# The queries' inverse norm as the scale of the exponential, in the 64-token attention of a hybrid network

## The chip, the cores and the metric

The kernel runs on one Trainium2 chip, on all 8 of its NeuronCores at once. Each core takes one of the 8 sequences of 512 tokens, and no core talks to another. The metric is device time in microseconds, of the slowest core. Engines are named as in the profile: PE is TensorE, PEld its weight loads, DVE is VectorE, ACT is ScalarE, POOL is GpSimd.

## What is computed

Eight blocks follow one another, each on `x` of 512 x 128 values a core, each with a layer norm ahead and a residual sum behind. The two `ffn` blocks at places 2 and 4 are the ones that matter here. Each has two layers, so four such layers run in all, and the attention in a layer is this (from the reference, cut):

```python
HEADS, DIM_HEAD, WINDOW = 8, 64, 64
def l2norm(t):
    return t / jnp.clip(jnp.linalg.norm(t, axis=-1, keepdims=True), 1e-12)
...
q = l2norm(q) * qs
k = l2norm(k) * ksc
q, k = rotary_xpos(q, k)
o = local_attention(q, k, v)
...
# inside local_attention
bq = q.reshape(b, h, w, WINDOW, d) * QK_SCALE
...
sim = jnp.einsum('bhwid,bhwjd->bhwij', bq, bk)
sim = jnp.where(mask, -jnp.finfo(sim.dtype).max, sim)
attn = jax.nn.softmax(sim, axis=-1)
out = jnp.einsum('bhwij,bhwjd->bhwid', attn, bv)
```

The inverse norm of a query is one number for each token and head, so it is a factor of a whole row of `sim`.

## The kernel before

The program is a list of stages, each with one instruction stream for each engine. The four layers are four runs of the class `Window`. In a layer the 512 tokens are four tiles `j` of 128 tokens (one token a partition), and two buffers `b = j % 2` alternate. Each engine goes through its own fixed list of steps, `WINDOW_ORDER`, written out by hand as "step tile"; an engine runs its steps strictly in that order, and every step waits (`done`) for semaphores of the steps that it needs. The steps that matter, for one tile:

- `project` and `project_v` (PE) make q, k and v; `raw` and `values` (ACT) copy them out of PSUM, and `raw` squares q and k.
- `square_sum` (DVE) sums the squares to 16 values a token (8 heads of q, 8 of k), at `SQUARE`; `root` (ACT, lines 731 and 733) makes a first guess of the inverse root by a logarithm and an exponential at `NORM`, and `norm` (DVE) refines it in three small instructions (lines 621, 623, 625).
- `parts` and `q_turn` (DVE) apply the rotary turn to q; `k_parts` (POOL) does so for k.
- `norm` then multiplies q (line 628) and k (line 630) by their inverse norms, 512 values a partition each.
- `turn_over` (PE, lines 816 and 820) transposes q and k, 128 x 128 a pair of heads; `keep_q` (DVE, line 635) and `keep_k` (ACT, line 737) copy the results out.
- `compare` (PE, lines 830 and 836) writes the mask and then q times k into two PSUM banks: even heads in one, odd heads in the other, 128 keys a head. `head_place(h)` says at which of the 8 places of the two banks head `h` stands.
- `max` (DVE, line 640) takes the negated row maximum of all 8 places in one instruction; `exp` (ACT, line 744) runs 8 exponentials of 128 x 128, each with its row maximum as the bias, a column of values read by address, and with a row sum (`accum_out`, which the profile shows as a second instruction, ACTIVATION_READ_ACCUMULATOR).
- `scale` (DVE, lines 645 and 647) divides by the sum, `turn_p` (PE, 843) transposes, `keep_low` (DVE, 652) and `keep_high` (ACT, 751) copy, `mix` (PE, 853) multiplies with v, `keep_o` (ACT, 756) copies, `out` (PE, 860) projects, and `add` (DVE, 656) adds to the stream. The gated feed-forward half (`shift`, `moments`, `h_norm`, `affine`, `gates`, `gelu`, `glu`, `down`, `h_add`) follows in the same lists, between the last attention steps.

The lists around the change, of the second half of a layer's attention:

```python
"scalar": "... raw 2, values 1, keep_k 1, exp 0, values 2, root 2, raw 3, keep_high 0, exp 1, keep_k 2, "
          "keep_o 0, values 3, root 3, keep_high 1, keep_o 1, exp 2, keep_k 3, keep_high 2, exp 3, keep_o 2, gelu 0, ..."
"vector": "... norm 1, parts 2, max 0, q_turn 2, keep_q 1, square_sum 2, scale 0, max 1, norm 2, keep_low 0, parts 3, keep_q 2, q_turn 3, "
          "scale 1, square_sum 3, add 0, keep_low 1, norm 3, max 2, keep_q 3, moments 0, add 1, scale 2, h_norm 0, max 3, ..."
```

Of the kernel before, what the change touches and what calls it, by code (L numbers as in the profile page):

```python
# [14 lines left out]
ALU = mybir.AluOpType  # L15
ACT = mybir.ActivationFunctionType
# [13 lines left out]
WIN_H, WIN_D, WINDOW, DEPTH = 8, 64, 64, 2  # L30
# [90 lines left out]
def hybrid_layers(nc, t, out):  # L121
    ctx = ExitStack()
    with ctx:
# [68 lines left out]
        def bank(s, k):  # L192
            return P[:, BANKS * s + k, :]

        def heads(ap, n):
            return ap.rearrange("p (h d) -> p h d", h=n)

        def over(ap, n, size):

            return ap.unsqueeze(2).broadcast_to([128, n, size])  # L200
# [22 lines left out]
        def stat(s, a, n=1):  # L223

            return small[:, s, a:a + n]
# [21 lines left out]
        signals = {}  # L247
# [65 lines left out]
        class Delta(Stage):  # L313
# [11 lines left out]
            def done(self, eng, signal, j, level=0):  # L325
                self.waits(eng)(signal, delta_place[signal, level, j])
# [227 lines left out]
            "pool": "k_parts 0, k_parts 1, k_parts 2, k_parts 3, ones 0, h_root 0, h_root 1, h_root 2, h_root 3"}  # L554
        KEYS = 2 * WINDOW
        window_counts = {k: TILES for k in (
            "projected", "k_projected", "v_projected", "q_raw", "k_raw", "v_kept", "squared", "sum_kept", "q_parts", "q_turned", "k_parts", "k_turned", "floored", "log", "guess", "root", "root_error", "norm", "q_normed", "k_normed", "qk_transposed", "q_kept", "k_kept", "similar", "max", "exp", "reciprocal", "scaled", "p_transposed", "p_low_kept", "p_high_kept", "mixed", "o_kept", "out", "added",
            "shifted", "h_stats", "h_mean", "h_var", "h_root", "h_normed", "h_turned", "fed", "gated", "gelu", "glued", "down", "h_added")} | {"cleared": 1, "ones": 1}
        wcv = carve([("raw", 2 * 1024), ("q", 2 * 512), ("k", 2 * 512), ("t", 512), ("tk", 512), ("sq", 1024), ("qT", 2 * 512), ("kT", 4 * (WINDOW + N)),
                     ("v", TILES * 512), ("vb", TILES * 512), ("p", 2 * 1024), ("pT", 2 * 1024), ("oT", 2 * 512)])  # L560
        two = lambda name, b, n=512: wcv(0, name)[:, n * b:n * b + n]
# [9 lines left out]
        SQUARE, MAX, Z, RZ, NORM, ROOT = 32, 64, 80, 96, 112, 144  # L571

        def head_place(h):

            return 4 * (h % 2) + h // 2

        class Window(Stage):
# [18 lines left out]
            def vector(self, eng, run, base):  # L596
# [20 lines left out]
                def norm(j, b, done):  # L617

                    square, guess, root = (stat(0, at + 16 * b, 16) for at in (SQUARE, NORM, ROOT))
                    done("guess", j)  # L620
                    eng.tensor_tensor(root, guess, guess, ALU.mult).then_inc(signals["root"], 1)
                    done("root", j)
                    eng.scalar_tensor_tensor(out=root, in0=root, scalar=-0.5 * RS_IN * RS_OUT, in1=square, op0=ALU.mult, op1=ALU.mult).then_inc(signals["root_error"], 1)
                    done("root_error", j)
                    eng.scalar_tensor_tensor(out=guess, in0=root, scalar=1.5 * RS_OUT, in1=guess, op0=ALU.add, op1=ALU.mult).then_inc(signals["norm"], 1)
                    done("norm", j)
                    done("q_turned", j)
                    eng.tensor_tensor(heads(two("q", b), 8), heads(two("q", b), 8), over(stat(0, NORM + 16 * b, 8), 8, WIN_D), ALU.mult).then_inc(signals["q_normed"], 1)
                    done("k_turned", j)
                    eng.tensor_tensor(heads(two("k", b), 8), heads(two("k", b), 8), over(stat(0, NORM + 16 * b + 8, 8), 8, WIN_D), ALU.mult).then_inc(signals["k_normed"], 1)  # L630

# [5 lines left out]
                def maximum(j, b, done):  # L637
                    done("similar", j)
                    done("exp", j - 2)
                    eng.tensor_reduce(stat(0, MAX + 8 * b, 8), P[:, 4 + 2 * b:6 + 2 * b, :].rearrange("p k (h c) -> p (k h) c", h=4), AX.X, ALU.max, negate=True)\  # L640
                        .then_inc(signals["max"], 1)

                def scale(j, b, done):
                    done("exp", j)
                    eng.reciprocal(stat(0, RZ + 8 * b, 8), stat(0, Z + 8 * b, 8)).then_inc(signals["reciprocal"], 1)
                    done("reciprocal", j)
                    eng.tensor_tensor(heads(two("p", b, 1024), 8), heads(two("p", b, 1024), 8), over(stat(0, RZ + 8 * b, 8), 8, KEYS), ALU.mult).then_inc(signals["scaled"], 1)
# [44 lines left out]
                def h_add(j, b, done):  # L692
# [5 lines left out]
                self.in_order(eng, base, WINDOW_ORDER["vector"], {  # L698
                    "moments": moments, "h_norm": h_norm, "affine": affine, "glu": glu, "h_add": h_add,
                    "parts": parts, "square_sum": square_sum, "q_turn": q_turn, "norm": norm, "keep_q": keep_q, "max": maximum, "scale": scale,  # L700
                    "keep_low": keep_low, "add": add}, state_turns(eng) if (run, self.depth) == (0, 0) else iter(()))
                if not self.last:
# [3 lines left out]
            def scalar(self, eng, run, base):  # L706
# [19 lines left out]

                def root(j, b, done):
                    done("floored", j)
                    done("q_normed", j - 2)
                    done("k_normed", j - 2)  # L730
                    eng.activation(stat(0, NORM + 16 * b, 16), stat(0, SQUARE + 16 * b, 16), ACT.Ln, scale=RS_IN).then_inc(signals["log"], 1)
                    done("log", j)
                    eng.activation(stat(0, NORM + 16 * b, 16), stat(0, NORM + 16 * b, 16), ACT.Exp, scale=-0.5).then_inc(signals["guess"], 1)
# [3 lines left out]
                    eng.activation(heads(wcv(0, "kT"), 4)[:, :, WINDOW + T * j:WINDOW + T * j + T], heads(bank(0, 2), 4), ACT.Copy).then_inc(signals["k_kept"], 1)  # L737

                def exponentials(j, b, done):
                    done("max", j)  # L740
                    done("p_transposed", j - 2)
                    done("reciprocal", j - 2)
                    for h in range(WIN_H):
                        ins = eng.activation(two("p", b, 1024)[:, KEYS * h:KEYS * h + KEYS], bank(0, 4 + 2 * b + h // 4)[:, KEYS * (h % 4):KEYS * (h % 4) + KEYS],  # L744
                                             ACT.Exp, bias=stat(0, MAX + 8 * b + h), accum_out=stat(0, Z + 8 * b + h))
                    ins.then_inc(signals["exp"], 1)

                def keep_high(j, b, done):
# [49 lines left out]
            def tensor(self, eng, run, base):  # L798
# [11 lines left out]
                    eng.matmul(bank(0, 2), feedT[:, 0, T * j:T * j + T], wqkv[:, self.depth, 1024:1536], start=True, stop=True).then_inc(signals["v_projected"], 1)  # L810

                def turn_over(j, b, done):
                    done("q_normed", j)
                    done("q_kept", j - 1)
                    for n in range(4):
                        eng.transpose(bank(0, 3)[:, 128 * n:128 * n + 128], two("q", b)[:, 128 * n:128 * n + 128], eye)
                    done("k_normed", j)
                    done("v_kept", j)
                    for n in range(4):
                        ins = eng.transpose(bank(0, 2)[:, 128 * n:128 * n + 128], two("k", b)[:, 128 * n:128 * n + 128], eye)  # L820
                    ins.then_inc(signals["qk_transposed"], 1)
# [1220 lines left out]
```

## Time and profile before

| | |
|---|---|
| median of 3 runs | 821.8 us (815.2 to 832.8) |
| the profiled execution, its time | 825.79 us |
| its span (first to last instruction), slowest core 0 | 824.0 us, mean granted clock 0.733 |
| spans of the other cores | 809.0 to 821.1 us |
| PE busy | 553.7 us (67%) |
| DVE busy | 542.5 us (66%) |
| ACT busy | 310.4 us (38%) |
| POOL busy | 181.3 us (22%) |

All views below are of core 0 of one profiled execution. Busy shares are averages over stages that differ; the four layers take a good third of the span. A timeline row gives the start and the length of a piece of work, and in brackets the idle time of its engine just before it with the engine and line that ended this idle time.

### The profile page before, as it was taken

What the parts mean: (1) busy time and instruction counts of PE and PEld (TensorE: products, weight loads), DVE (VectorE), ACT (ScalarE), POOL (GpSimd) and SP (SyncE); (2) the same over time, 40 slices, a digit from 0 to 9 for tenths busy, and PEclk for the clock granted to TensorE, in tenths of its full rate; (3) what the DMA queues carried; (4) which work ended last, traced back from release to release, by engine and by line L of the source; (5) the groups of instructions that cost most, each with busy time, mean ns of one, the idle gap of its engine ahead of it and who ended that gap; (6) DMA issues with size and microseconds to landing.
All of it is one profiled execution on the core that took longest, in us unless ns stands there. A gap on an engine that the chain in (4) does not pass through costs nothing. (4 is left out here: it accounts for less than half of the span.)

```text
span 824.0 us, 19029 instructions; the slowest of 8 cores (809.0 to 824.0 us)
## 1 busy us (share of the span) xinstructions
PE 553.7 (67%) x7836; PEld 419.7 (51%) x7836; DVE 542.5 (66%) x1487; ACT 310.4 (38%) x835; POOL 181.3 (22%) x190
## 2 busy tenths in 40 slices
PE   3899757886778466685676699956355655446164
PEld 2799724682468133572365446744255645445033
DVE  4896569966985439866986647648758713311787
ACT  2232237433644024743652556633014332111130
POOL 3473253104310125204311000000013220221100
PEclk9899766777777558998899759986567655555565
DMA  8530000000000000000000000000000000000000
GB/s 211 136 97 2 0 1 0 2 1 0 1 2 1 0 0 1 1 2 0 1 3 1 1 1 2 1 1 0 0 1 2 3 5 5 4 4 5 0 1 13
DMA packets 12605, 10.55 MB, mean 13 GB/s; under 512 B 6519, under 2 KB 11238, under 8 KB 12390
## 3 DMA queue, kind: packets, MB, share of 16 engines
q1 hardware_dynamic: 12518, 9.33, 4.3%
q8 instruction: 62, 1.02, 0.5%
q14 instruction: 25, 0.20, 0.1%
HBM read 9.06 MB, written 0.26 MB: 11 GB/s over the span
## 5 line engine op out<-in xcount | busy, mean ns | idle before, releaser
L1740 PE MATMUL P<-arena 32*32 32x17 f32 x3840 | 63.6, 207 | 46.9 <-issue 46.9
L1740 PEld LDWEIGHTS P<-arena 32*32 32x32 f32 x3840 | 59.2, 146 | 49.9 <-issue 49.9
L474 PE MATMUL P<-arena 128*128 128x128 f32 (+1 forms) x448 | 53.5, 277 | 4.9 <-issue 3.1
L474 PEld LDWEIGHTS P<-arena 128*128 128x128 f32 x448 | 51.7, 192 | 6.7 <-issue 4.7
L231 POOL TENSOR_TENSOR small<-small,minus_half 128x4 f32<-128x4 f32 x11 | 11.1, 1009 | 198.2 <-DVE small L942 190.0
L1683 ACT ACTIVATE arena<-P 128x136 f32<-128x136 f32 x60 | 17.2, 287 | 97.6 <-PE P L1740 97.6
L744 ACT ACTIVATE arena<-P,small 128x128 f32<-128x128 f32 x128 | 44.9, 381 | 4.1 <-DVE small L640 3.8
L460 POOL TENSOR_TENSOR arena<-arena,masks 128x512 f32<-128x512 f32 x24 | 31.6, 1325 | 27.9 <-PE P L474 21.5
L1256 ACT ACTIVATE arena<-P,small 128x128 f32<-128x128 f32 (+3 forms) x64 | 30.1, 524 | 20.2 <-DVE small L1183 20.2
L1046 PE MATMUL P<-masks,arena 128*128 128x128 f32 x40 | 10.8, 422 | 39.8 <-DVE arena L948 16.0
L609 DVE TENSOR_REDUCE small<-arena 128x16 f32<-128x1024 f32 x16 | 19.4, 1211 | 22.2 <-ACT arena L717 22.2
L883 PE MATMUL P<-feedT,w 128*128 128x128 f32 (+1 forms) x192 | 30.6, 320 | 5.1 <-DVE feedT L680 5.1
L1720 PE MATMUL P<-feedT,gwa 128*128 128x128 f32 x136 | 25.0, 369 | 11.5 <-DVE arena L1610 10.9
L795 POOL TENSOR_TENSOR small<-small,minus_half 128x1 f32<-128x1 f32 x16 | 9.0, 562 | 106.8 <-DVE small L665 106.8
L1189 DVE COPY arena<-P 128x128 f32<-128x128 f32 (+3 forms) x32 | 15.7, 492 | 24.8 <-PE P L1326 24.7
L1340 PE MATMUL P<-arena 128*32 128x128 f32 x320 | 31.5, 298 | 0.0
L803 PE MATMUL P<-wqkv,feedT 128*128 128x512 f32 x32 | 22.6, 794 | 12.2 <-DVE feedT L1003 6.3
L883 PEld LDWEIGHTS P<-feedT,w 128*128 128x128 f32 (+1 forms) x192 | 26.8, 211 | 7.5 <-DVE feedT L680 7.3
L1720 PEld LDWEIGHTS P<-feedT,gwa 128*128 128x128 f32 x136 | 24.2, 281 | 12.3 <-DVE arena L1610 11.3
L1595 POOL TENSOR_TENSOR arena<-arena 128x2176 f32<-128x2176 f32 x3 | 13.3, 4441 | 77.9 <-DVE arena L1645 77.9
L779 POOL TENSOR_TENSOR arena<-arena,turnt 128x256 f32<-128x256 f32 x16 | 14.4, 900 | 71.7 <-ACT arena L713 71.1
L710 ACT ACTIVATE arena<-P 128x512 f32<-128x512 f32 x16 | 9.4, 586 | 54.5 <-PE P L803 54.5
(321 smaller groups left out, 1570.4 us busy)
## 6 DMA issues: line engine op xcount, KB each, us to landing
wqkv<-in_L_ffn_wqkv SPq DMA_DIRECT2D x1, 1536.0 KB
gwa<-in_gates_a SPq DMA_DIRECT2D x1, 1088.0 KB, 5.4
turnt<-in_rope SPq DMA_DIRECT2D x2, 512.0 KB, 5.9
masks<-in_masks SPq DMA_DIRECT2D x1, 960.0 KB, 7.0
w<-in_L_ffn_w SPq DMA_DIRECT2D x1, 682.0 KB
wwo<-in_L_ffn_wo SPq DMA_DIRECT2D x1, 512.0 KB
fw<-in_routed_w SPq DMA_DIRECT2D x1, 320.0 KB
x<-in_x SPq DMA_DIRECT2D x1, 256.0 KB, 3.2
```

The lines of the kernel that those rows point to most:

```text
L460: eng.tensor_tensor(heads(dcv(j, "off"), 4), heads(dcv(j, "AT"), 4), each(masks[:, M_OFF + level, :], 4), ALU.mult).then_inc(signals["off" ...
L474: ins = eng.matmul(out_[:, n * h:n * h + n], lhs[:, 128 * h:128 * h + 128], rhs[:, n * h:n * h + n], start=True, stop=True)
L609: eng.tensor_reduce(stat(0, SQUARE + 16 * b, 16), heads(wcv(0, "sq"), 16), AX.X, ALU.add).then_inc(signals["sum_kept"], 1)
L744: ins = eng.activation(two("p", b, 1024)[:, KEYS * h:KEYS * h + KEYS], bank(0, 4 + 2 * b + h // 4)[:, KEYS * (h % 4):KEYS * (h % 4) + KEYS ...
L803: eng.matmul(bank(0, 0), tokens, w(0), start=True, stop=True).then_inc(signals["projected"], 1)
L883: ins = eng.matmul(to[0:n, 128 * c:128 * c + 128], w1[:, self.depth, HID * half + lo:HID * half + lo + n], feedT[:, 0, T * j:T * j + T], s ...
L1189: eng.tensor_copy(c_pT[:, n % 2, 0, 0:keys], P[:, 2 * s, 0:keys]).then_inc(signals["p_even_kept"], 1)
L1256: ins = eng.activation(c_p[:, s, h, 0:keys], P[:, 2 * s + h, 0:keys], ACT.Exp, bias=stat(0, CMAX + 2 * s + h))
L1340: ins = eng.matmul(P[rows, 6 + j % 2, T * (head // 4):T * (head // 4) + T], c_v[:, k, head, :], c_pT[:, n % 2, h, T * k:T * k + T], start= ...
L1683: eng.activation(g_prefix[:, blocks_of(j), place, :], product, ACT.Copy).then_inc(signals["prefix_kept"], 1)
L1720: ins = eng.matmul(all_logits[:, c], gwa[:, ROWS * c:ROWS * c + ROWS] if c < CELL else gwv[:, :], tokens, start=True, stop=True)
L1740: ins = eng.matmul(bank_[rows, b], g_turned[rows, g % TURNED_SLOTS, at, place - 1], g_prefix[rows, TILE_BLOCKS * j + b, place - 1], start= ...
```

## The change

The queries are no longer multiplied by their inverse norm. The scores are then too large by a factor per row, and the factor enters at the exponential, as its `scale`, again a column read by address. Since the bias is the negated row maximum of the scores, a new small DVE instruction (line 641 after the change, signal `max_scaled`) multiplies the 8 maxima by the 8 inverse norms, in the order of `head_place`. The 8 exponentials now take the heads in the order 0 to 7 and read the banks in turn, where before they read the places in their order. The steps' lists are not changed.

```diff
@@ norm (DVE)
                     done("norm", j)
-                    done("q_turned", j)
-                    eng.tensor_tensor(heads(two("q", b), 8), heads(two("q", b), 8), over(stat(0, NORM + 16 * b, 8), 8, WIN_D), ALU.mult).then_inc(signals["q_normed"], 1)
                     done("k_turned", j)
@@ maximum (DVE)
                         .then_inc(signals["max"], 1)
+                    done("max", j)
+                    eng.tensor_tensor(stat(0, MAX + 8 * b, 8).rearrange("p (e n) -> p e n", e=2), stat(0, MAX + 8 * b, 8).rearrange("p (e n) -> p e n", e=2),
+                                      stat(0, NORM + 16 * b, 8).rearrange("p (n e) -> p e n", e=2), ALU.mult).then_inc(signals["max_scaled"], 1)
@@ root (ACT)
-                    done("q_normed", j - 2)
+                    done("exp", j - 2)
@@ exponentials (ACT)
-                    done("max", j)
+                    done("max_scaled", j)
...
                     for h in range(WIN_H):
-                        ins = eng.activation(two("p", b, 1024)[:, KEYS * h:KEYS * h + KEYS], bank(0, 4 + 2 * b + h // 4)[:, KEYS * (h % 4):KEYS * (h % 4) + KEYS],
-                                             ACT.Exp, bias=stat(0, MAX + 8 * b + h), accum_out=stat(0, Z + 8 * b + h))
+                        place = head_place(h)
+                        ins = eng.activation(two("p", b, 1024)[:, KEYS * place:KEYS * place + KEYS], bank(0, 4 + 2 * b + h % 2)[:, KEYS * (h // 2):KEYS * (h // 2) + KEYS],
+                                             ACT.Exp, bias=stat(0, MAX + 8 * b + place), scale=stat(0, NORM + 16 * b + h), accum_out=stat(0, Z + 8 * b + place))
@@ turn_over (PE)
-                    done("q_normed", j)
+                    done("q_turned", j)
```

On DVE, in layer 2 from `norm 1` to `scale 0`; 628 multiplies q and 630 k before, and 640 is the row maximum. Before:

```order
L628 TENSOR_TENSOR arena<-arena,small 128x512 [waits q_turned,norm]
L630 TENSOR_TENSOR arena<-arena,small 128x512 [waits k_turned]
L602 TENSOR_TENSOR arena<-arena,turnt 128x8x32 [waits q_turned,qk_transposed,q_raw]
L603 TENSOR_TENSOR arena<-arena,turnt 128x8x32
L604 TENSOR_TENSOR arena<-arena,turnt 128x512
L640 TENSOR_REDUCE small<-P 128x8 [waits similar]
L615 TENSOR_TENSOR arena<-arena 128x512 [waits q_parts]
L635 COPY arena<-P 128x512 [waits qk_transposed]
```

The same place now, where 628 multiplies k, 638 is the maximum and 641 the new multiplication:

```order
L628 TENSOR_TENSOR arena<-arena,small 128x512 [waits k_turned,norm]
L602 TENSOR_TENSOR arena<-arena,turnt 128x8x32 [waits q_turned,qk_transposed,q_raw]
L603 TENSOR_TENSOR arena<-arena,turnt 128x8x32
L604 TENSOR_TENSOR arena<-arena,turnt 128x512
L638 TENSOR_REDUCE small<-P 128x8 [waits similar]
L641 TENSOR_TENSOR small<-small 128x8 [waits max]
L615 TENSOR_TENSOR arena<-arena 128x512 [waits q_parts]
L633 COPY arena<-P 128x512 [waits qk_transposed]
```

One instruction of 512 values a partition is gone from each `norm`, and one of 8 values stands behind each maximum, ahead of whatever DVE does next.

On ACT, at `exp 0` and `root 2` of the same layer. Before:

```order
L744 ACTIVATE arena,small<-P,small 128x128 [waits max]
L744 ACTIVATE arena,small<-P,small 128x128 x7
L721 ACTIVATE arena<-P 128x512 [waits v_projected]
L724 ACTIVATE arena<-P 64x512
L725 ACTIVATE arena<-P 64x512
L731 ACTIVATE small<-small 128x16 [waits k_normed,q_normed,floored]
```

And now:

```order
L746 ACTIVATE arena,small<-P,small 128x128 [waits max_scaled]
L746 ACTIVATE arena,small<-P,small 128x128 x7
L722 ACTIVATE arena<-P 128x512 [waits v_projected]
L725 ACTIVATE arena<-P 64x512
L726 ACTIVATE arena<-P 64x512
L732 ACTIVATE small<-small 128x16 [waits k_normed,exp,floored]
```

Nothing has changed its place; the exponentials wait for the new product, and `root` for the exponentials two tiles back, which stand ahead of it in ACT's own list.

## Rows read from the trace of the kernel before

**Rows 1.** Busy time by stretch, layers 1 to 4: stretch, length, PE, PEld, DVE, ACT, POOL, PEclk.

```profile
107.90:188.20 80.30, 61.40 (x474) 44.48 (x474) 64.58 (x156) 40.30 (x121) 21.77 (x24) 0.72 0.00 1
191.10:270.20 79.10, 61.63 (x474) 43.40 (x474) 57.59 (x115) 40.08 (x121) 22.18 (x24) 0.73 0.00 1
301.10:373.40 72.30, 52.47 (x474) 36.65 (x474) 56.36 (x112) 40.18 (x121) 22.21 (x24) 0.90 0.00 1
376.50:449.40 72.90, 52.17 (x474) 36.48 (x474) 57.21 (x115) 38.90 (x120) 22.19 (x24) 0.90 0.00 1
```

**Rows 2.** One line's instructions, whole span: count, shortest/median/longest ns.

```profile
L628 DVE TENSOR_TENSOR arena<-arena,small x16: 691/693/1644, 121.5 to 420.0; 128x512 f32<-128x512 f32 x16
...
L645 DVE RECIPROCAL small<-small x16: 186/203/204, 137.7 to 432.0; 128x8 f32<-128x8 f32 x16
...
L621 DVE TENSOR_TENSOR small<-small x16: 163/166/1227, 119.9 to 419.3; 128x16 f32<-128x16 f32 x16
```

**Rows 3.** Timeline of DVE, layer 2, `norm 1` to `scale 0`.

```profile
212.59 0.69 DVE L628 TENSOR_TENSOR arena<-arena,small 128x512 f32<-128x512 f32 x1
213.20 1.76 DVE L630 TENSOR_TENSOR arena<-arena,small 128x512 f32<-128x512 f32 x1
...
216.15 1.21 DVE L640 TENSOR_REDUCE small<-P 128x8 f32<-128x1024 f32 x1
...
220.33 0.20 DVE L645 RECIPROCAL small<-small 128x8 f32<-128x8 f32 x1 [0.43 <-ACT arena L744]
220.56 1.23 DVE L647 TENSOR_TENSOR arena<-arena,small 128x1024 f32<-128x1024 f32 x1
```

**Rows 4.** Timeline of ACT, layer 2: first of `exp 0`, what follows it, what follows `exp 1`.

```profile
217.40 0.37 ACT L744 ACTIVATE arena<-P,small 128x128 f32<-128x128 f32 x1 [1.00 <-DVE small L640]
...
220.15 0.64 ACT L721 ACTIVATE arena<-P 128x512 f32<-128x512 f32 x1
...
227.66 0.65 ACT L737 ACTIVATE arena<-P 128x512 f32<-128x512 f32 x1
```

**Rows 5.** Timeline of ACT, other stages: 128x128 with and without a column operand.

```profile
18.91 1.14 ACT L423 ACTIVATE arena<-P,masks 128x128 f32<-128x128 f32 x4
...
456.53 0.28 ACT L1235 ACTIVATE arena<-P 128x128 f32<-128x128 f32 x1 [9.62 <-PE P L1299]
456.70 0.27 ACT L1236 ACTIVATE arena<-P 128x128 f32<-128x128 f32 x1
...
553.04 0.29 ACT L1017 ACTIVATE arena<-arena 128x128 f32<-128x128 f32 x1
...
553.33 0.29 ACT L1017 ACTIVATE arena<-arena 128x128 f32<-128x128 f32 x1
```

**Rows 6.** Timeline of DVE and PE, layer 2: `scale 1`, and `compare 2` behind `add 0`.

```profile
230.44 0.19 DVE L645 RECIPROCAL small<-small 128x8 f32<-128x8 f32 x1
...
233.56 0.99 PE L830 MATMUL P<-window_mask,eye_bf 128*128 128x512 bf16 x2 [0.35 <-DVE hs L656]
```

**Rows 7.** Timeline of ACT, layer 2: `keep_o 1`, which `exp 2` follows.

```profile
238.01 0.60 ACT L756 ACTIVATE arena<-P 128x512 f32<-128x512 f32 x1 [3.80 <-PE P L853]
```

**Rows 8.** Timeline of layer 3, `max 2` to `scale 3`.

```profile
345.79 1.22 DVE L640 TENSOR_REDUCE small<-P 128x8 f32<-128x1024 f32 x1
...
347.04 0.37 ACT L744 ACTIVATE arena<-P,small 128x128 f32<-128x128 f32 x1
...
350.53 0.59 PE L830 MATMUL P<-window_mask,eye_bf 128*128 128x512 bf16 x2 [2.04 <-ACT arena L737]
...
352.22 1.23 DVE L640 TENSOR_REDUCE small<-P 128x8 f32<-128x1024 f32 x1 [0.30 <-PE P L836]
...
353.22 0.60 ACT L751 ACTIVATE arena<-P 128x512 f32<-128x512 f32 x1 [2.79 <-PE P L843]
...
353.71 0.36 ACT L744 ACTIVATE arena<-P,small 128x128 f32<-128x128 f32 x1
...
356.64 0.20 DVE L645 RECIPROCAL small<-small 128x8 f32<-128x8 f32 x1 [0.66 <-ACT arena L744]
```

More of the change, by code:

```diff
@@ L556, in hybrid_layers @@
         window_counts = {k: TILES for k in (
-            "projected", "k_projected", "v_projected", "q_raw", "k_raw", "v_kept", "squared", "sum_kept", "q_parts", "q_turned", "k_parts", "k_turned", "floored", "log", "guess", "root", "root_error", "norm", "q_normed", "k_normed", "qk_transposed", "q_kept", "k_kept", "similar", "max", "exp", "reciprocal", "scaled", "p_transposed", "p_low_kept", "p_high_kept", "mixed", "o_kept", "out", "added",
+            "projected", "k_projected", "v_projected", "q_raw", "k_raw", "v_kept", "squared", "sum_kept", "q_parts", "q_turned", "k_parts", "k_turned", "floored", "log", "guess", "root", "root_error", "norm", "k_normed", "qk_transposed", "q_kept", "k_kept", "similar", "max", "max_scaled", "exp", "reciprocal", "scaled", "p_transposed", "p_low_kept", "p_high_kept", "mixed", "o_kept", "out", "added",
             "shifted", "h_stats", "h_mean", "h_var", "h_root", "h_normed", "h_turned", "fed", "gated", "gelu", "glued", "down", "h_added")} | {"cleared": 1, "ones": 1}
```

## The prediction

> **What bounds the kernel now.** I read the spans of the cores first. The slowest core is core 0 with 824.0 us (the table above); its execution took 825.8 us by the clock outside, 1.8 us more than its span and 4.0 us (0.5%) more than the median of 821.8 us. So what I add up below is made against 825.8 us and then laid on the median.
>
> Second, the busy time by stretch. The four layers of 64-token attention last 80.3, 79.1, 72.3 and 72.9 us, 304.6 us together, and nothing outside them is touched by the change [rows 1]. In each of them DVE and PE are busy for some 52 to 65 us, ACT for 40. No engine is full over a whole layer, so a layer is bounded by a chain that changes engines, and what a shorter instruction is worth depends on which wait ends last at its place. The last two layers have a granted clock of 0.90 and are 6.5 us shorter than the second, which has 0.73 and the same work (79.1 against the mean of 72.3 and 72.9); this is the price of TensorE's clock in one layer, and I come back to it.
>
> Third, the timeline of a layer. Until `scale 0` DVE runs without a gap: from `norm 0` on the queue of DVE is what everything waits for. At `scale 0` it first stands still, 0.43 us, for the exponentials of tile 0 [rows 3]. These began when the maximum was there, after ACT had idled 1.00 us for it [rows 4]. From there DVE is full again up to `add 0`, which releases `compare 2` on PE [rows 6]; after that the chain is latency: `max 2`, `exp 2`, `keep_k 3`, `compare 3`, `turn_p 2`, `keep_high 2`, `exp 3`, `scale 3` [rows 8], and `turn_p 3` and the feed-forward half behind it. The same waits stand at the same places in all four layers; where they differ I say so.
>
> **The change part by part.**
>
> *Taken away: the multiplication of q.* 16 instructions of 128x512, a median of 0.69 us each [rows 2]. They overlap their neighbours: the one at 212.59 is followed by the next start at 213.20, so one takes 0.61 us out of DVE's queue [rows 3]. All 16 would be 9.8 us, and that is the ceiling of a gain if DVE's queue set the end everywhere. It doesn't: `norm 3` stands behind `add 0`, and DVE then waits for `compare 2`, so the fourth instruction of each layer was covered and saves nothing. Three of four count.
>
> *Also taken away: the wait of the q transposes for the norm.* They can start at `q_turned`. The k transposes behind them in PE's list still wait for the norm, and `keep_q` waits for both, so nothing comes earlier by it but the k part, which moves up by the same 0.61 us that I have counted. Worth nothing more. `root` now waits for exponentials that lie ahead of it on the same engine; nothing too.
>
> *Added: 16 multiplications of 128x8 on DVE.* The nearest rows are the reciprocal of 128x8, 0.20 us, whose successor waits for its result and starts 0.23 us after it [rows 2, 3], and a product of 128x16, 0.166 us at the median [rows 2]. I take 0.23 us, for the new instruction waits for the maximum in the same way. The other end is the longest of the 128x16 products, 1.23 us, which happens while POOL works on k [rows 2]; at `max 0` and `max 2` of the layer I looked at POOL has nothing to do, so that end is unlikely for most of them. Each of these instructions stands in DVE's queue and, where ACT waits for it, in the latency too.
>
> *Added: a second column operand on 128 exponentials.* The trace has no ACTIVATE with both, so I bound it. A step of 8 takes from 217.40 to 220.15, so 0.344 us for an exponential with its row sum and one column operand [rows 4]. Four copies of 128x128 with one column operand and no sum take 1.14 us [rows 5]; a single instruction of that size with one column is 0.37 us long [rows 4], so they start (1.14 - 0.37) / 3 = 0.26 us apart. Two copies without any column operand start 0.17 us apart [rows 5]. One operand costs 0.09 us there. With a row sum, a square without a column operand comes every 0.29 us [rows 5] against the 0.344: there it costs 0.05 us. Nothing at all is the lower end: the two columns might be fetched side by side, and I can exclude a gain, since an operand more gives the engine nothing back. I take 0.09 us, because in the row without a sum the distance from start to start is the operand's own fetch, and in the pair with a sum part of the first fetch may lie under the sum's instruction, which the second could no longer do. That is E = 8 x 0.09 = 0.72 us a step; the other values are E = 8 x 0.05 = 0.40, and E = 0 as the end.
>
> The Trainium skill ("ScalarE: Activation LUTs", under "What ACT_TABLE_LOAD costs") says that each [128,1] pointer operand adds about 93 ns to an ACTIVATE. The copies' row agrees, and the pair with a sum shows 49 ns for the first operand, which this rule would not give. By the rule as it stands, E would be an estimated 0.74 us and the sum below 0.3 us longer.
>
> *The banks in turn.* The exponentials now change the PSUM bank at each head. I cost it at nothing: ACT waits for nobody within a step, and each instruction reads one bank only.
>
> *The sum, for one layer.* At `exp 0` DVE is earlier by 2 x 0.61 (tiles 0 and 1) and later by 0.23: -0.99 us. `exp 0` ends at -0.99 + E. `scale 0` waited for it before and does so now, so DVE is at -0.99 + E as well; the 0.43 us of idle time only stays. Then come `max 1` with +0.23 and `norm 2` with -0.61, so `add 0` and with it `compare 2` are at E - 1.37. The step `exp 1` has slack: it ends at 227.66, its reader `scale 1` starts at 230.44, 2.8 us later [rows 4, 6], so its E is free. `max 2` ends at 347.01 and `exp 2` starts at 347.04 [rows 8]: here the +0.23 is on the path, in layers 1, 3 and 4; in layer 2 ACT came from `keep_o 1` at 238.01, later than the maximum, and the 0.23 is hidden [rows 7]. `exp 2` adds E, and PE waits for ACT behind it [rows 8]. `exp 3` starts behind `keep_high 2`, which began at 353.22, while the maximum was there at 353.45, so the product just about fits under that copy; the step adds E, and DVE waits 0.66 us for it [rows 8]. The end of the layer is at 3E - 1.14 in three layers and 3E - 1.37 in layer 2.
>
> With E = 0.72 that is +1.02 three times and +0.79 once: **+3.9 us**. The profiled execution of 825.8 would become 829.7, and the median 821.8 becomes **825.7 us**, a ratio of 1.005. What the DVE gets is real (some 6 us less busy), but three of four exponential steps lie on the path and cost more than it gives.
>
> **The rivals.**
>
> *Half the price.* The second column costs 0.05 us like the first one in the pair with a sum. E = 0.40 gives +0.06 in three layers and -0.17 in one, nothing in all: 821.8 us. For it speaks that it is the only row with the sum's instruction in it; against it the argument on the overlap above.
>
> *No price.* E = 0 gives -1.14 three times and -1.37 once, -4.8 us: 817.0 us. The gain that an eye on DVE alone would expect. No row shows a column operand for nothing, which speaks against it.
>
> *The clock turns against it.* The last two layers run at 0.90, the first two at 0.73 with the same code [rows 1], so the level isn't fixed by the work alone, and the changed gaps on PE (q transposes split from the k transposes, longer waits for the exponentials) can tip it. If both later layers fall to the second one's state, each loses 6.5 us: +13 and +3.9 make 838.7 us, slower by 2.1%. It decides from both layers on; one alone gives 832. For it speaks that the change lengthens PE's waits; against it that they grow by under 1 us in waits of 2 us.
>
> *The clock turns for it.* The same in the other direction, two more layers at 0.90: -13 and +3.9, 812.7 us. The cores' own spread, 809.0 to 824.0 us, is of this size.
>
> That the change doesn't do what it says isn't among the rivals: the instruction is gone from the list. A contention with POOL can move single DVE instructions by about 1 us, as the k multiplication at 213.20 that takes 1.76 us [rows 3]; the shift of 0.6 us against POOL can make or break such a meeting once a layer, which I put into the width.
>
> **How the numbers follow.** 0.55 for the forecast (825.7), 0.15 for half the price (821.8), 0.10 for no price (817.0), 0.07 for the clock against (838.7), 0.08 for the clock in favour (812.7), 0.05 for anything else, mostly POOL. The range reaches to 812 on one side and to 836 on the other, which leaves out the clock case above and the odd rest, some 1 in 8, and takes in the spread of the three runs (815.2 to 832.8). 2% of 821.8 is 16.4 us, about what a measurement of this kernel can tell from no change: under 805.4 or over 838.2. All cases but the clock against lie inside; faster by over 2% gets 0.03, since the ceiling of 9.8 us would have to be passed, by the clock; slower by over 2% gets 0.07.
>
> **What the profile after would show.** The exponentials' starts 0.43 us apart and single ones near 0.47 us long (0.39 and 0.42 at half the price, 0.344 and 0.38 at none). The new product some 0.17 to 0.20 us long. DVE's busy time down by some 8 us (11 out, 3 in). The idle time of DVE ahead of the reciprocal up from 0.43 and 0.66 us at `scale 0` and `scale 3`, and none at `scale 1`, as before. The layers with a clock as before longer by some 1 us. The prediction is wrong if the distance stays at 0.344, if `scale 0` no longer waits, or if a layer's clock changes its level.

## The result, and the profile after

| | before | after |
|---|---|---|
| median, runs on one chip | 818.44 us (6 runs) | 824.63 us (6 runs) |
| ratio, 95% interval | | 1.0094 [1.0055, 1.0133] |
| profiled execution | 825.79 us | 822.52 us |
| DVE busy / ACT busy | 542.5 / 310.4 us | 536.0 / 322.6 us |

The change makes the kernel 0.9% slower (4.5 to 10.9 us by the interval, 7.7 us in the middle), which is under the 2% that was set as the mark for a clear change, and yet more than the 3.9 us that were forecast. The ratio leaves out executions in which the cores of one die ran slower than the others at a lower granted clock, so it isn't the quotient of the two medians. The two profiled executions say nothing on the difference by themselves: the one of before happened to be long. All rows of after in this section are of core 4, its slowest (span 820.7 us).

First the operations, one line's instructions in the view by source line: count, shortest/median/longest ns, then the idle time of the engine ahead of them, then who waited.

```profile
L746 ACT ACTIVATE arena<-P,small x128: 447/467/491, 132.3 to 426.9; 128x128 f32<-128x128 f32 x128
L746 ACT ACTIVATION_READ_ACCUMULATOR arena<-P,small x128: 191/215/239, 132.6 to 427.2; 128x1 f32 x128
its engine sat idle before it (us, times) until:
  DVE small L641: 7.4, 5
who waited for it (us, times):
  DVE small L646: 15.4, 12
...
L641 DVE TENSOR_TENSOR small<-small x16: 166/168/170, 132.1 to 422.7; 128x8 f32<-128x8 f32 x16
```

An exponential is 467 ns long, as the prediction expected (near 0.47 us), the product 168 ns. The idle time of DVE ahead of the reciprocal is 15.4 us in 12 places, that is at three tiles of each layer; `scale 1` has none, as forecast.

Second, the busy time by stretch, layers 1 to 4 (the columns are those of [rows 1]):

```profile
106.00:184.50 78.50, 55.87 (x471) 39.78 (x474) 63.07 (x156) 43.25 (x121) 21.31 (x24) 0.84 0.00 1
187.30:262.40 75.10, 52.11 (x471) 36.93 (x474) 55.65 (x116) 43.10 (x121) 21.70 (x24) 0.90 0.01 1
293.00:367.40 74.40, 52.27 (x471) 37.20 (x474) 54.69 (x112) 43.14 (x121) 21.78 (x24) 0.90 0.00 1
370.20:447.70 77.50, 56.40 (x471) 41.21 (x474) 55.75 (x115) 41.97 (x120) 21.69 (x24) 0.83 0.01 1
```

Layer 3 has a granted clock of 0.90 in both, so it can be set against the third row of [rows 1]: 74.40 against 72.30 us, 2.1 us longer where 1.0 was forecast. The timeline of this layer in after, `norm 3` to `keep_high 2`:

```profile
334.27 0.28 DVE L657 TENSOR_TENSOR hs<-hs,P 128x128 f32<-128x128 f32 x1
...
335.69 0.69 DVE L628 TENSOR_TENSOR arena<-arena,small 128x512 f32<-128x512 f32 x1
336.39 1.23 DVE L638 TENSOR_REDUCE small<-P 128x8 f32<-128x1024 f32 x1
...
337.49 0.60 ACT L758 ACTIVATE arena<-P 128x512 f32<-128x512 f32 x1 [2.15 <-PE P L855]
337.65 0.17 DVE L641 TENSOR_TENSOR small<-small 128x8 f32<-128x8 f32 x1
337.99 0.45 ACT L746 ACTIVATE arena<-P,small 128x128 f32<-128x128 f32 x1
...
341.47 0.63 ACT L738 ACTIVATE arena<-P 128x512 f32<-128x512 f32 x1
341.64 0.20 DVE L646 RECIPROCAL small<-small 128x8 f32<-128x8 f32 x1 [1.55 <-ACT arena L746]
...
342.41 0.38 PE L832 MATMUL P<-window_mask,eye_bf 128*128 128x512 bf16 x1 [2.82 <-ACT arena L738]
342.72 1.98 PE L838 MATMUL P<-arena 64*64 64x128 f32 x32
344.63 1.79 PE L845 MATMUL P<-masks,arena 128*128 128x128 f32 x8
344.77 1.23 DVE L638 TENSOR_REDUCE small<-P 128x8 f32<-128x1024 f32 x1 [1.19 <-PE P L838]
...
346.47 0.60 ACT L753 ACTIVATE arena<-P 128x512 f32<-128x512 f32 x1 [4.37 <-PE P L845]
346.96 0.45 ACT L746 ACTIVATE arena<-P,small 128x128 f32<-128x128 f32 x1
```

Read it from above. `exp 2` takes from 337.99 to 341.47, 3.48 us, where a step took 2.75 [rows 4], so E = 0.73. The first row of `max 2` has no bracket: DVE did not wait for `compare 2` there. Then PE waits 2.82 us ahead of `compare 3` instead of 2.04 [rows 8], and what it does next is slow: its 32 matmuls take 1.98 us, and the 8 transposes of `turn_p 2` 1.79 us. In before the same two stand one behind the other with 1.10 and 1.09 us:

```profile
351.05 1.10 PE L836 MATMUL P<-arena 64*64 64x128 f32 x32
352.09 1.09 PE L843 MATMUL P<-masks,arena 128*128 128x128 f32 x8
```

Those are 1.6 us on the path, since `keep_high 2` and `exp 3` wait for them (PE's start to `keep_high 2`'s start: 353.22 - 350.53 = 2.69 us in [rows 8], 346.47 - 342.41 = 4.06 here, 1.37 us more). The granted clock of the same two stretches, the wait and the work behind it (column PEclk, the third from the end), in before and then in after:

```profile
346.50:350.50 4.00, 1.99 (x18) 1.80 (x17) 2.51 (x9) 3.87 (x18) 0.56 (x1) 1.00 0.01 2
350.50:353.20 2.70, 2.67 (x45) 2.10 (x45) 2.40 (x4) 0.00 (x0) 0.00 (x0) 1.00 0.03 6
```
```profile
338.40:342.40 4.00, 1.20 (x11) 1.13 (x11) 2.23 (x8) 3.70 (x17) 0.56 (x1) 1.00 0.01 2
342.70:346.40 3.70, 3.70 (x43) 3.35 (x43) 2.28 (x5) 0.00 (x0) 0.00 (x0) 0.54 0.02 4
```

So after the longer wait the clock falls from the upper to the lower of its two levels (2.4 and 1.2 GHz), just while the chain runs through PE. Everything behind `exp 3` is 2.1 us late in this layer. But one pair of layers doesn't show that the longer wait caused the fall. In layer 3 of before the clock fell too, only earlier, over the 32 matmuls of `mix 0` (start and length, then the stretch):

```profile
336.02 1.99 PE L853 MATMUL P<-arena 128*64 128x64 f32 x32
```
```profile
336.00:339.40 3.40, 3.03 (x35) 2.33 (x35) 3.40 (x4) 2.81 (x14) 2.72 (x2) 0.50 0.02 5
```

In after `mix 0` takes 1.17 us in this layer. What differs for certain is which steps the low stretch hits. The theory that went to the chip: about 0.5 us a layer of the change is operand against multiplication, and the rest is the clock behind PE's wait.

### The profile page after: what moved, and what is told of

Its sections match the earlier page's. It is cut to its first block and busy times, and to the rows that moved or that the text cites. A ratio compares the mean times of both kernels' runs of the same rounds, so it can differ in the third digit from the quotient of the medians.

```text
span 820.7 us, 19017 instructions; the slowest of 8 cores (813.2 to 820.7 us)
## 1 busy us (share of the span) xinstructions
PE 540.9 (66%) x7824; PEld 412.0 (50%) x7836; DVE 536.0 (65%) x1487; ACT 322.6 (39%) x835; POOL 179.4 (22%) x190
## 5 line engine op out<-in xcount | busy, mean ns | idle before, releaser
L746 ACT ACTIVATE arena<-P,small 128x128 f32<-128x128 f32 x128 | 56.6, 467 | 7.5 <-DVE small L641 7.4
L812 PE MATMUL P<-wqkv,feedT 128*128 128x512 f32 x32 | 25.1, 877 | 12.8 <-ACT arena L738 12.8
L1722 PE MATMUL P<-feedT,gwa 128*128 128x128 f32 x136 | 24.8, 367 | 11.5 <-DVE arena L1612 10.9
L885 PE MATMUL P<-feedT,w 128*128 128x128 f32 (+1 forms) x192 | 27.3, 296 | 5.3 <-DVE feedT L681 5.3
L428 ACT ACTIVATE arena<-P 128x512 f32<-128x512 f32 x24 | 14.3, 598 | 41.6 <-PE P L474 41.6
L711 ACT ACTIVATE arena<-P 128x512 f32<-128x512 f32 x16 | 9.4, 587 | 52.5 <-PE P L805 52.5
L805 PE MATMUL P<-wqkv,feedT 128*128 128x512 f32 x32 | 21.0, 743 | 12.2 <-DVE feedT L1005 6.6
```

What stands on the lines that cost most here:

```text
L746: ins = eng.activation(two("p", b, 1024)[:, KEYS * place:KEYS * place + KEYS], bank(0, 4 + 2 * b + h % 2)[:, KEYS * (h // 2):KEYS * (h // ...
L885: ins = eng.matmul(to[0:n, 128 * c:128 * c + 128], w1[:, self.depth, HID * half + lo:HID * half + lo + n], feedT[:, 0, T * j:T * j + T], s ...
L1722: ins = eng.matmul(all_logits[:, c], gwa[:, ROWS * c:ROWS * c + ROWS] if c < CELL else gwv[:, :], tokens, start=True, stop=True)
```

## The experiments

The ratio is given for each; besides it I use two finer measures. The **mean span** is the mean of the spans of all 8 cores over the executions that the ratio uses, set against the same of the kernel before on the same chip, with the standard error of the difference in brackets. The **count of slow steps** is of one profiled execution, 8 cores by 4 layers: in how many of the 32 layers `compare 3` took 1.35 us or more (mostly 2.0) instead of 1.1, read from the timelines. Before has 11, after 15; and `turn_p 0` was slow (1.6 to 2.0 us) in none of before and in 7 of after. The count alone doesn't tell the time: two kernels below have counts of 17 and 15 and are 2.9 us longer and no longer than before.

**The removal alone.** The product and the scale operand are taken out of after. The scores then aren't divided by the queries' norm.

```diff
-                    done("max", j)
-                    eng.tensor_tensor(stat(0, MAX + 8 * b, 8)..., stat(0, NORM + 16 * b, 8)..., ALU.mult).then_inc(signals["max_scaled"], 1)
-   ... bias=stat(0, MAX + 8 * b + place), scale=stat(0, NORM + 16 * b + h), accum_out=...
+   ... bias=stat(0, MAX + 8 * b + place), accum_out=...
```

> The changed kernel without its two additions: the queries' inverse norm is left out altogether, so neither the multiplication of q nor the product on the maxima nor the scale of the exponentials is there (the scores are not normalised by the queries; this part of the computation is left out). Theory A, the chain of the forecast with the price of the second column that the changed kernel's trace shows (0.79 us a step of 8): every layer ends 2 x 0.61 + 0.61 = 1.8 us earlier than before, 7.3 us in all, ratio 0.991. Theory B, TensorE's clock makes up a good part of the result because PE waits longer for the exponentials: with shorter waits than before the gain is larger than the chain gives, 9 to 13 us, 0.985 to 0.989. If the multiplication of q had been covered after all, 1.000.

Measured: 0.988 [0.980, 0.9959], mean span -9.3 us (1.7). That is near the whole ceiling of 9.8 us rather than three quarters of it (7.3), though with this error it doesn't exclude the latter. `compare 3` is slow in 2 of 32 layers.

**The operand alone.** Before, with a column of ones as the scale of each exponential.

```diff
-   ... bias=stat(0, MAX + 8 * b + h), accum_out=...
+   ... bias=stat(0, MAX + 8 * b + h), scale=ones8[:, h:h + 1], accum_out=...
```

> The kernel before with one thing added: the 128 exponentials take a second column operand, a scale of ones, nothing else moves. Theory A: 0.79 us on each of three steps of a layer that are on the path, 2.4 us a layer, +9.5 us, ratio 1.012; a step of 8 takes 3.54 us instead of 2.75. Theory B: the longer waits of PE cost clock on top, +12 to +16 us, 1.015 to 1.020. If the operand were fetched under other work in the end, 1.000.

Measured: 1.015 [1.0099, 1.0202], mean span +11.0 us (0.9). `compare 3` is slow in 27 of 32 layers of the profiled execution, which at 841.6 us was a long one, so the count compares only roughly.

```profile
L745 ACT ACTIVATE arena<-P,small,ones x128: 447/466/492, 133.8 to 440.4; 128x128 f32<-128x128 f32 x128
```

**The product alone.** Before, with the small product of after written to a spare place, and the exponentials waiting for it.

```diff
+                    done("max", j)
+                    eng.tensor_tensor(spare[:, 8 * b:8 * b + 8]..., stat(0, MAX + 8 * b, 8)..., stat(0, NORM + 16 * b, 8)..., ALU.mult).then_inc(signals["max_scaled"], 1)
...
-                    done("max", j)
+                    done("max_scaled", j)
```

> The kernel before with the small product alone: 16 multiplications of 128x8 behind the maxima, written to a column set that nobody reads, and the exponentials wait for them. Theory A: 0.21 us at max 0 and max 1 and, in three layers, at max 2: +0.6 a layer, +2.3 us, ratio 1.003. Theory B: the same and whatever the clock does, 1.00 to 1.01. A rival in which the extra wait between DVE and ACT is what made the change slow: +6 us or more, 1.008.

Measured: 1.0062 [1.0012, 1.0113], mean span +2.9 us (1.2). The prediction had 2.5 us for it (0.23 us three times in three layers, twice in one), which fits, but the interval is wide. `compare 3` is slow in 17 layers.

**The order of the banks alone.** Before, with the heads in the order 0 to 7.

```diff
-   bank(0, 4 + 2 * b + h // 4)[:, KEYS * (h % 4):KEYS * (h % 4) + KEYS]
+   bank(0, 4 + 2 * b + h % 2)[:, KEYS * (h // 2):KEYS * (h // 2) + KEYS]
```

> The kernel before with the exponentials in the changed order alone: heads 0 to 7, so that each reads the other PSUM bank than the one ahead of it. Both theories: nothing, 1.000, a step of 8 stays at 2.75 us. If the change of banks costs anything, the step is longer and the ratio above 1.003. It is also a second look at how much a kernel that does the same work differs by TensorE's clock from execution to execution.

Measured: 1.0076 [0.9995, 1.0158], which decides nothing, but mean span -1.0 us (1.6), and an exponential is 381 ns long as before (380). The banks in turn cost nothing that shows. `compare 3` is slow in 15 layers, as in after, and yet the kernel is no longer than before.

**Work in PE's wait.** If the rest of the loss is the clock behind PE's wait, then work in this wait must give it back. Three matmuls, whose result nobody reads, stand ahead of `compare 3` in after, and in a second kernel in before.

```diff
+                    if j == TILES - 1:
+                        for n in range(3):
+                            eng.matmul(bank(0, 1), feedT[:, 0, T * j:T * j + T], wqkv[:, self.depth, 0:512], start=True, stop=True)
                     done("q_kept", j)
                     done("k_kept", j)
```

> The changed kernel, and PE is given three matmuls of 128x512 (1.6 us at the higher clock, written to a bank that is free then) ahead of compare 3 in each layer, where the changed kernel leaves it idle for 2.8 us. The work is otherwise the same. Theory A (operand alone, the clock plays no part in the difference): nothing but a small loss where the filler delays compare 3, 1.010 to 1.012 against the kernel before, and compare 3 as fast or slow as ever. Theory B: compare 3 and turn_p 2 run at the higher clock on all cores (1.1 us each instead of 2.0 and 1.6 to 2.0), 1 to 1.8 us a layer come back where they ran slowly, ratio 1.002 to 1.007.

> The kernel before with the same filler, where PE is idle for 2.0 us ahead of compare 3. Theory A: 1.000 to 1.002. Theory B: the layers in which compare 3 ran slowly in the profile of before (about half of them) get 1.5 us shorter, 0.996 to 0.998; less than in the changed kernel, where the wait is longer.

Measured: after with it 1.001 [0.9972, 1.0048], mean span +2.1 us (0.7); before with it 1.0016 [0.9984, 1.0049], mean span 0.0 us (0.5). `compare 3` and `turn_p 2` are slow in no layer of either. For after that is just better than expected; for before the expected gain (0.996 to 0.998) is missing, although its slow steps are gone too. The timeline of PE, after with the filler, layer 3 (835 and 841 are `compare`, 848 is `turn_p`, 828 the filler, which takes 2.74 us and not the expected 1.6, and so fills nearly the whole wait):

```profile
337.95 2.74 PE L828 MATMUL P<-wqkv,feedT 128*128 128x512 f32 x6
341.11 0.38 PE L835 MATMUL P<-window_mask,eye_bf 128*128 128x512 bf16 x1 [0.42 <-issue]
341.42 1.10 PE L841 MATMUL P<-arena 64*64 64x128 f32 x32
342.45 1.09 PE L848 MATMUL P<-masks,arena 128*128 128x128 f32 x8
```

After lay at 1.0094 without the filler and at 1.001 with it, each against before on its own chip, and the intervals don't meet: the filler takes away most of the loss and leaves 2.1 us (0.7). How much of that is the clock of the steps behind the wait, the profiled executions tell only in part (mean of 8 cores). The four layers sum to 303.4 us in after and to 298.5 with the filler. Of these 4.9 us, `compare 3` and `turn_p 2` make 3.2, and `gates 2` and `gates 3` of the feed-forward half are at the low level in 1 layer instead of 5. All other stages sum to 515.1 us and 511.7; neither edit touches them, and why they differ stays open. In before the filler makes the same two steps fast, but there the gates are slow in 7 layers (filled) against 8, and nothing comes back.

**The change for the tile that can afford it.** The step `exp 1` has slack, so tile 1 alone takes its queries' norm in the exponential, and the three others stay as before.

```diff
-                    eng.tensor_tensor(heads(two("q", b), 8), heads(two("q", b), 8), over(stat(0, NORM + 16 * b, 8), 8, WIN_D), ALU.mult).then_inc(signals["q_normed"], 1)
+                    if j != 1:
+                        eng.tensor_tensor(heads(two("q", b), 8), heads(two("q", b), 8), over(stat(0, NORM + 16 * b, 8), 8, WIN_D), ALU.mult).then_inc(signals["q_normed"], 1)
...
+   ... **({"scale": stat(0, NORM + 16 * b + h)} if j == 1 else {}), ...
```

> The change for tile 1 of each layer alone; the other three tiles are as before. The step exp 1 has 2.8 us of slack, so its second operand costs nothing, and the multiplication of q in norm 1 stands in DVE's queue. Theory A: -0.61 + 0.21 = -0.4 us a layer, -1.6 us, ratio 0.998, faster than both kernels. Theory B: the same mechanism, but the clock may give or take more than that, 0.99 to 1.005. If the step exp 1 were on the path, +0.4 a layer, 1.002.

Measured: 1.0008 [0.998, 1.0036], mean span +0.4 us (0.7). The expected 1.6 us isn't there. The fastest layers 3 and 4 are 71.5 and 72.2 us long, 0.8 and 0.7 under [rows 1], but `compare 3` is slow in 15 layers. That the clock ate it isn't shown: the kernel with the banks in turn also has 15, at the time of before. The experiment stays undecided.

**Without the row maximum.** Queries and keys are normed, so the scores are bounded and the softmax is the same without the subtraction, which is left out. One column operand is then left in after (the scale), none in before.

```diff
-                    eng.tensor_reduce(stat(0, MAX + 8 * b, 8), P[:, 4 + 2 * b:6 + 2 * b, :]..., AX.X, ALU.max, negate=True)\
-                        .then_inc(signals["max"], 1)
```

> The changed kernel without the row maximum: neither the maximum nor the product is there and the exponentials have one column operand, the scale, instead of two (the subtraction of the row maximum is left out of the softmax; for these inputs the scores that are seen stay below 13). It tests the price of the operand from the other side: the change with as many operands as before. Theory A: a step of 8 takes 2.75 us again, DVE loses 1.13 us a maximum and 0.61 us a multiplication of q, and the exponentials start 1.2 us earlier: 4 to 5 us a layer, ratio 0.976 to 0.982. If the scale as such is slow, whatever the number of operands, the step stays at 3.54 us and the ratio is 0.985 to 0.990.

> The kernel before without the row maximum: no reduction, no bias at the exponentials, queries still multiplied by their inverse norm. Queries and keys are normed, so the scores are bounded and the softmax is the same one without the subtraction; only that subtraction is left out. Its partner is the version after without the maximum, which measured 0.986 (0.9809 to 0.9913). Theory (the operand's price decides): exponentials have no column operand, a step takes 8 x 0.29 = 2.35 us against 2.75 there, so 0.4 us less on each of the three path steps of a layer, against 3 x 0.61 us on DVE for the q multiplication before exp 0 and add 0: longer than its partner by about 4 x (1.8 - 1.2) = 2.5 us if both are on the path, ratio about 0.989. Rival (the queries' multiplication is off the path anyway once the reductions are gone, DVE having slack): shorter than the partner by 4 x 1.2 = 4.8 us, ratio about 0.980.

Measured: after without maximum 0.9861 [0.9809, 0.9913], mean span -11.7 us (0.7); before without maximum 0.9869 [0.9845, 0.9894], -10.3 us (0.4). For after the expected ratio was 0.976 to 0.982; the step does take 2.75 us again, so the operand costs the same whether bias or scale, but the gain is smaller than expected. The exponentials of the two kernels (740 is after with the scale, 741 before with no operand), and two of before that start one behind the other:

```profile
L740 ACT ACTIVATE arena<-P,small x128: 357/382/408, 132.6 to 414.0; 128x128 f32<-128x128 f32 x128
```
```profile
L741 ACT ACTIVATE arena<-P x128: 269/300/330, 131.6 to 409.5; 128x128 f32<-128x128 f32 x128
...
310.75 0.28 ACT L741 ACTIVATE arena<-P 128x128 f32<-128x128 f32 x1
311.00 0.29 ACT L741 ACTIVATE arena<-P 128x128 f32<-128x128 f32 x1
```

From start to start it is 0.25 us without an operand, 0.344 with one [rows 4], and 0.435 with two (3.48 / 8). Each operand costs 0.09 us, the first like the second. With equal starting points the exchange of a multiplication for an operand is nearly even: the two kernels differ by 1.4 us of mean span (0.8) for after's side. PE's wait ahead of `compare 3` is 1.14 to 1.36 us in before without maximum, and `compare 3` is slow in no layer, without any filler; in after without maximum the wait is mostly 1.9 us, and 4 layers are slow.

**Operand and removal, each with the filler.** The same edits as in the first two experiments, each with the three matmuls in PE's wait.

> The kernel before with a second column operand (ones) on the 128 exponentials, and the filler ahead of compare 3. The same without filler was 1.015 (1.0099 to 1.0202). Its own baseline is the kernel before with the filler, 1.0016 (0.9984 to 1.0049). Theory (operand on the path in three steps of four, clock apart): 3 x 0.79 us a layer, 9.5 us in all, minus what hides, so 1.0016 + 0.0116 = 1.013. If the operand's price is mostly that of the clock, which the filler takes away: at most 1.006. If all four steps are on the path: 12.6 us, 1.017.

> The kernel after without the small product and without the scale operand, with the filler. The queries are not divided by their norms here, so part of the computation is left out; only its time is of use. Without filler it was 0.988 (0.980 to 0.9959). Theory: the multiplication of q is on the path three times a layer, 1.83 us, 7.3 us in all against the filled kernel before (1.0016): 0.993. The layers should then be 2.3 + 0.23 to 0.46 us shorter than those of the filled version after. Rival (the fourth multiplication counts too, since DVE was late at max 2): 9.8 us, 0.990. Rival (the gain was mostly clock): within 0.003 of the filled kernel before.

Measured: the operand with filler 1.006 [1.0036, 1.0084], mean span +6.5 us (0.4), where it was +11.0 without; the removal with filler 0.9884 [0.9856, 0.9912], mean span -9.6 us (0.6), as without. So the filler gives something back in the two kernels whose exponentials are longer (after and this one) and nothing measurable in before and in the removal. The whole-kernel ratio of the operand is under the expected 1.013; that of the removal fits four multiplications (0.990) and not three (0.993). The shortest of the 8 cores for each layer, with the clock's part mostly out of it (us, from the timelines):

| with filler | layer 1 | 2 | 3 | 4 | sum, against before |
|---|---|---|---|---|---|
| before | 76.7 | 72.9 | 72.6 | 72.8 | |
| removal only | 74.3 | 70.7 | 70.3 | 70.7 | -9.0 |
| operand only | 78.3 | 75.7 | 74.5 | 75.8 | +9.3 |
| after | 76.8 | 73.4 | 73.3 | 73.4 | +1.9 |

Three of four operand steps at 8 x 0.093 = 0.74 us are 8.9 us for the four layers; 9.3 fits. Four multiplications of 0.61 us are 9.8, three are 7.3; 9.0 lies nearer to four. The operand's whole-kernel +6.5 us is less than these 9.3. Some 1.3 us of that is the gates: they were at the low level in 7 of 32 layers of the filled before, at some 3.1 us each, and in 5 here, at less than 2 us each, so the mean of the 8 cores differs by 8.0 us and not by 9.3. The other 1.5 us I can't place.

**The best of it.** After without the row maximum, and with the filler.

> The kernel after without the row maximum (the subtraction is left out) and with the three idle-filling matmuls of 128x512 ahead of compare 3. Theory (TensorE's clock is a separate term that the waits ahead of compare 3 set): the filler keeps compare 3, turn_p 2 and the gates at their fast durations as it did with the maximum, and the version without maximum (0.986) gains another 2 to 5 us, 0.981 to 0.984. Rival: without the maximum the waits of TensorE are already short enough, the filler has nothing to win and takes 0.6 us a layer from compare 3: 0.986 to 0.989.

Measured: 0.9785 [0.9748, 0.9822], 799.67 against 817.33 us, the fastest kernel of this study; 0.981 to 0.984 was expected. It is 5.4 us of mean span under the one without filler, but the layers of the two profiled executions sum to nearly the same (283.6 and 284.3 us, the mean of 8 cores), and the rest of the difference lies in stages that neither edit touches. So that the filler earned it isn't shown.

## Why the prediction was right, and where it was wrong

The forecast, 825.7 us against 821.8 (a ratio of 1.005), had the direction and a change under 2%; 1.0094 [1.0055, 1.0133] lies just above it. That it came so near is partly luck, as the sum below shows. Step by step:

- *The second operand, 0.09 us, E = 0.72.* Right: 0.091 us and E = 0.73 by the step in layer 3. The rule in the Trainium skill ("ScalarE: Activation LUTs", under "What ACT_TABLE_LOAD costs") that a [128,1] pointer operand adds about 93 ns agrees with this case for both operands (0.25, 0.344, 0.435 us). The prediction set a row against it that gave 49 ns (54 by the two rounded figures that it names, 0.344 and 0.29 us); this row was a square of another source (`arena` and not PSUM) [rows 5], and an operation with another source is no baseline for the price of an operand.
- *Three of four steps on the path.* Right: +9.3 us for the operand alone in the table above, and DVE waits for the exponentials 12 times and not 16.
- *The rivals of half the price and of no price* fall with it.
- *The multiplication of `norm 3` was covered.* Wrong. "DVE then waits for `compare 2`" does not hold: the maximum at 345.79 has no wait before it [rows 8], so DVE was still late from `norm 3`, and all four count. So it was in 30 of the 32 layers on the 8 cores of before. The row stood there; a missing bracket is a reading too. In layer 3 `exp 2` starts 45.94 us behind the layer's start in before and 44.99 in after, 0.95 us earlier, where the forecast has E - 1.14 = -0.42; the fourth multiplication's 0.61 makes it -1.03. With the fourth counted, the forecast would have been 2.4 us lower.
- *The product, 0.23 us, mostly exposed.* Not contradicted: +2.9 us (1.2) alone, against 2.5.
- *DVE less busy by some 8 us.* Measured 6.5 (542.5 to 536.0 us, of two different cores); the rest isn't placed.
- *"If a layer's clock changes its level" as an all-or-none rival of 6.5 us a layer, with 0.07.* This is the step that failed: the forecast's sum has no term for the clock. The 6.5 us came from core 0 of before, whose layers 1 and 2 had two things at once. The upper granted clock was 0.81 there (the row below, layer 2) and 1.00 in layers 3 and 4, and `gates 2` and `gates 3` were at the low level. Cores 2 to 5 of the same execution had 1.00 in layer 2, which took 74.4 or 74.5 us. By the prediction's own sign, a layer whose clock changes, it would even be wrong: layer 2 went from 0.73 to 0.90 and layer 4 from 0.90 to 0.83. That sign compared different cores, and it can't tell the change from such differences. Within a layer the clock falls for single steps, and costs 1.4 to 1.6 us where it hits `compare 3` and `turn_p 2`. The prediction had the row of PE's wait of 2.04 us [rows 8] and the two steps behind it in its chain, and priced their clock at nothing. The filler bears this out in part: with it after comes back by 0.8% and before by nothing.

```profile
241.00:260.00 19.00, 16.38 (x182) 14.66 (x182) 13.30 (x40) 8.98 (x31) 1.67 (x4) 0.81 0.01 2
```

Added up: the exchange is +1.9 us by the table (9.3 for the operand and 9.0 for the multiplication were measured, which leaves 1.6 for the product), and the filler takes away some 6 of the 7.7 us. Between the profiled executions of after without and with the filler, 3.2 us are seen in `compare 3` and `turn_p 2` and some in the gates; but before has such slow steps too, and gains nothing by the filler. So that most of the loss goes with a filled wait is shown; that all of it is the clock of the steps behind the wait isn't. The forecast of +3.9 was too high on the first by 2 us and had nothing for the second. That the two missed in opposite ways is why it came out near: luck, not a better account.

## What to carry to other kernels

Take a multiplication off one engine for an operand on another only if the other engine has slack at that step; here 0.61 us of DVE was bought with 0.73 us of ACT, three times of four on the path. When a change lengthens a wait of TensorE, price the steps right behind this wait at the lower clock as well, as a case of its own: here that was 1.4 us where the wait grew by 0.78. And before a step is called covered, look for the wait that covers it: no bracket, no cover.

## What the runs showed of the hardware

- A [128, 1] column operand (bias or scale) adds 0.09 us to each 128x128 ACTIVATE with a row sum, the first as much as the second: 0.25, 0.344 and 0.435 us from start to start; median lengths 300, 382 and 467 ns.
- TensorE's granted clock was 1.00 while it waited 2.82 us, and 0.54 in the 3.7 us of full work behind the wait (1.98 us for 32 matmuls that take 1.10 otherwise); behind a wait of 2.04 us it stayed at 1.00 in layer 3 of before. It isn't the wait alone: `compare 3` was slow in 11 of 32 layers of before, in five of them behind this same 2.04 us, and in 15 of after, where it was fast behind waits of 2.8 to 3.1 us in the 17 others. Behind waits of 1.14 to 1.36 us (before without maximum) it was slow in none of 32.
- Three matmuls of 128x512 without a use in that wait took the slow `compare 3` from 15 layers of 32 to none in after and from 11 to none in before. After came back from 1.0094 to 1.001; before stayed at 1.0016.
